# Reordering a pipelined graph-network, attention and expert kernel: the second inner product ahead of ranks and scores, the second norm a turn later, the silus in two pairs

## The chip, the cores and the metric

The kernel runs on one core of a Trainium2 chip. The metric is device time in microseconds (us) of one execution; each kernel is given as the median of its runs.

## The reference, cut to what matters

128 batches of 128 tokens with 128 features, float32. Two residual layers follow each other:

```
x1  = x  + gnn(layernorm(x), adj)           # agg = adj @ ln; h = agg @ W1 + b1 (512 wide)
                                            # h = silu(rmsnorm(h) * w);  out = h @ W2 + b2
ln2 = layernorm(x1)
x2  = ln2 + attention(rmsnorm(ln2))         # 4 heads, 2 key/value heads, rope, causal softmax
out = x1 + x2 + experts(rmsnorm(x2))        # 8 experts, the best 2 of each token, gated
```

The kernel works out the mean square of `h` without `h` itself, from `agg` and the Gram matrix of W1. It makes the attention's normed input `hn` in one step from x1, as (x1 - mean) * rstd2, and `ln2` as `hn` times a ratio. The router's logits are made of two parts: one from the values' product (`ln_logits`, scaled by that ratio) and one from the attention's projection.

## The kernel before, in words

**Two stages.** In the first, 32 groups of four batches go through the graph network, attention and the routing, and every token's row is scattered to two lists (two of eight experts) in memory by GpSimd's indirect DMAs, eight a group. In the second, 272 tiles of 128 rows go through the experts. The change touches the first stage alone.

**The first stage is a pipeline of turns, written out by hand.** Each engine has a list of steps with a stage letter, and runs the list once a turn, strictly in that order. In turn i, stage A works on group i, B on group i-1, C on i-2, D on i-3, and Z, which prepares, on group i+1. Turns -1 to 3 and 31 to 34 are written out; 4 to 30 are one hardware loop of 27 turns. Between engines only semaphores order the work. A wait stands in front of the step that needs it and holds up everything behind it on its engine.

**The steps that matter**, each with what it needs:

- TensorE (PE): `aggregate` (L1032), `probs_turn` (transposes of the probabilities, L1136), `gram_aggregate` (L1048), `hn_turn` (transposes of `hn`, L1100), `attend` (L1155), `rsum_turn` (L1165), `mean_square` (L1053), `keys` (L1105), `queries_values` (L1110, L1117), `project` (L1042), `spread` (L1063), `hidden_1` (the first two of four chunks of agg @ W1, L1074), `scores` (the mask's four products L1123, then 64 small ones L1128), `ranks` (L1184), `hidden_2` (the last two chunks, L1079), `gnn_out` (two products for the bias L1084, then h @ W2, L1089). The second chunk of `hidden_1` waits for `logits_done`, because its bank holds the projection until the logits are read; `ranks` waits for `chosen_done`.
- VectorE (DVE): `probsT_out` copies the transposed probabilities of heads 0 to 2 out of PSUM (L820), `norm_2` makes `hn` (L777), `gates` works out the two gates of a token in five small steps (L863 to L873), `ropes_k` and `ropes_q` (L785 to L798), `x2_out` (L764 to L769), `scale_hid` scales one chunk of h (L725), `choose` picks the two experts, `maxes` takes the row maxima of the scores, one head each (L807), `ranked`, and `x1_out`: for either half of the group the residual add (L739) and its statistics (L744), then means and variances.
- ScalarE (ACT): `exps` (L545, needs the maxima), copies out of PSUM (`agg_out`, `probsT_out` of head 3 L560, `rsum_widen`, `hnT_out`, `rsumT_out`, `v_out` L537, `rrms_out` L520), `norm_1` (ln1 of the next group, four Identity, L513), `x2_squares` (L586), `ln2_out` (four Copy of `hn`, L573), `silus` (four Silu, one a chunk, L525).
- GpSimd (POOL): `rstd_1` (four small steps for norm 1), `rrms_1` (needs `ms_done`), `ratio_2`, `add_epsilon`, `scatter` (eight indirect DMAs, L462), `rstd_2` (L417, needs the variances of `x1_out`, and `norm_2` needs it), `rrms_2`.

The functions that the change touches, and what calls them:

Of the kernel before, what the change touches and what calls it, by code (L numbers as in the profile page):

```python
# [8 lines left out]
ALU = mybir.AluOpType  # L9
ACT = mybir.ActivationFunctionType  # L10
# [3 lines left out]
PER_GROUP = 4  # L14
# [49 lines left out]
def gnn_attention_moe(nc, t):  # L64
    ctx = ExitStack()
    with ctx:
        def sb(name, shape, dt=F32):
            return ctx.enter_context(nc.sbuf_tensor(name, shape, dt))
# [75 lines left out]
        rstd2 = sb("rstd2", [128, PER_GROUP])  # L144
        ratio_parts = sb("ratio_parts", [128, 2, PER_GROUP])
        ratio2 = sb("ratio2", [128, PER_GROUP])
        ln2 = sb("ln2", [128, PER_GROUP, DIM])
        hn = sb("hn", [128, PER_GROUP, DIM])
# [69 lines left out]
        def S(name):  # L218

            if name not in sems:  # L220
                sems[name] = sem(name)
            return sems[name]
# [60 lines left out]
        def x1_of(g, lo=0, hi=COLS):  # L283
            return xs[:, bass.ds(g, 1), lo:hi].rearrange("p g n -> p (g n)")
# [76 lines left out]
        def _(pool):  # L361
# [57 lines left out]
            def ratio_2(b):  # L419

                pool.wait_ge(S("ln_var2_done"), b + 1)
                pool.wait_ge(S("rstd2_done"), b + 1)
                pool.tensor_tensor(ratio_parts[:, 1, :], var2[:, 1, :], rstd2[:], ALU.mult)
                pool.tensor_tensor(ratio_parts[:, 0, :], var2[:, 0, :], minus_half[:], ALU.pow
                                   ).then_inc(S("ratio_parts_done"), 1)
                pool.wait_ge(S("ratio_parts_done"), b + 1)
                pool.wait_ge(S("ln2_done"), b)
                pool.tensor_tensor(ratio2[:], ratio_parts[:, 0, :], ratio_parts[:, 1, :], ALU.mult
                                   ).then_inc(S("ratio2_done"), 1)

# [24 lines left out]
            def scatter(d):  # L455
# [4 lines left out]
                for k in range(CHOICES):  # L460
                    for n in range(PER_GROUP):
# [3 lines left out]

            pipelined(pool, [("D", tokens_step), ("D", sums_out), ("A", rrms_1), ("Z", rstd_1),
                             ("B", ratio_2), ("Z", add_epsilon), ("B", ln_logits_out), ("D", scatter), ("A", rstd_2),
                             ("C", rrms_2)],

# [22 lines left out]
        def _(act):  # L492
# [28 lines left out]

            def silus(a):
                for c in range(GNN_CHUNKS):
                    act.wait_ge(S("scaled_done"), 4 * a + c + 1)
                    act.activation(hid[:, c, :], hid[:, c, :], ACT.Silu, scale=rmsw[:, c:c + 1]  # L525
                                   ).then_inc(S("silu_done"), 1)

            def hnT_out(b):
# [27 lines left out]
            def probsT_out(c):  # L556

                act.wait_ge(S("pT_psum"), 4 * c + 4)
                act.wait_ge(S("y_psum"), c)
                act.copy(probsT[:, HEADS - 1, :], pb[HEADS][:]).then_inc(S("pT_last_done"), 1)  # L560

# [5 lines left out]

            def ln2_out(b):
                act.wait_ge(S("ratio2_done"), b + 1)
                act.wait_ge(S("hn_done"), b + 1)  # L570
                act.wait_ge(S("x2_done"), b)
                for n in range(PER_GROUP):
                    last = act.activation(ln2[:, n, :], hn[:, n, :], ACT.Copy, scale=ratio2[:, n:n + 1])  # L573
                last.then_inc(S("ln2_done"), 1)
# [21 lines left out]
            def numerators(d):  # L596
# [3 lines left out]

            pipelined(act, [("C", exps_1), ("A", agg_out), ("C", exps_2), ("C", probsT_out), ("C", rsum_widen), ("B", hnT_out),
                            ("D", numerators), ("D", flat_out), ("C", rsumT_out), ("B", v_out), ("A", rrms_out), ("Z", norm_1), ("C", x2_squares), ("B", ln2_out),
                            ("A", silus)], once={1: other_weights})


# [35 lines left out]
        def _(dve):  # L641
# [91 lines left out]

            def x1_out(a):

                for half in range(2):
                    x1 = x1_of(a, half * COLS // 2, (half + 1) * COLS // 2)
                    dve.wait_ge(S("gnn_psum"), 2 * a + half + 1)
                    dve.tensor_tensor(x1, pa[half][:, 0:COLS // 2], x1, ALU.add).then_inc(S("x1_done"), 1)  # L739
                    dve.wait_ge(S("x1_done"), 2 * a + half + 1)  # L740

                    dve.sem_inc(S("x1_seen"), 1)
                    for n in range(2 * half, 2 * half + 2):
                        last = dve.bn_stats(stats2[:, n, :], x1_of(a, n * DIM, (n + 1) * DIM))  # L744
                last.then_inc(S("stats2_done"), 1)
                dve.wait_ge(S("stats2_done"), a + 1)
                dve.sem_inc(S("stats2_seen"), 1)
                for n in range(PER_GROUP):
                    last = dve.bn_aggr(mv2[:, n, :], stats2[:, n, :])
                last.then_inc(S("mv2_done"), 1)  # L750

                dve.wait_ge(S("mv2_done"), a + 1)
                dve.wait_ge(S("ratio_parts_done"), a)
                dve.tensor_scalar(var2[:, 1, :], mv2[:, :, 1], 1.0 + RMS_EPS, RMS_EPS * LN_EPS, ALU.mult, ALU.add  # L754
                                  ).then_inc(S("var2_done"), 1)
                dve.tensor_scalar(var2[:, 0, :], mv2[:, :, 1], LN_EPS, None, ALU.add).then_inc(S("ln_var2_done"), 1)
# [15 lines left out]
            def norm_2(b):  # L772
                dve.wait_ge(S("rstd2_done"), b + 1)
                dve.wait_ge(S("hnT_psum"), b)
                dve.wait_ge(S("ln2_done"), b)
                for n in range(PER_GROUP):
                    last = dve.tensor_scalar(hn[:, n, :], x1_of(b, n * DIM, (n + 1) * DIM), mv2[:, n, 0:1],  # L777
                                             rstd2[:, n:n + 1], ALU.subtract, ALU.mult)
                last.then_inc(S("hn_done"), 1)
# [30 lines left out]
            def maxes_1(b):  # L810
                maxes(b, range(2))

            def maxes_2(b):
                maxes(b, range(2, HEADS))

# [8 lines left out]

            def probsT_out_2(c):

                dve.wait_ge(S("probs_done"), 4 * c + 4)
                dve.wait_ge(S("rsum_wide_done"), c)
                dve.reciprocal(rsum[:], prob_sums[:]).then_inc(S("rsum_done"), 1)
                probsT_out(c, range(2, HEADS - 1))  # L830

# [61 lines left out]
            def slots(d):  # L893
# [4 lines left out]

            pipelined(dve, [("C", probsT_out_1), ("B", norm_2), ("C", probsT_out_2), ("A", gram_product),
                            ("Z", stats_1), ("D", slots), ("A", ms_out), ("C", yT_out), ("B", ropes_k), ("D", gates),  # L900
                            ("B", ropes_q), ("C", x2_out), ("A", scale_hid_1), ("C", choose),
                            ("B", maxes_1), ("A", scale_hid_2), ("B", maxes_2), ("C", ranked), ("A", x1_out)],
                      once={0: gram_weights, 1: routing_tables})

# [94 lines left out]
        def _(pe):  # L999
# [94 lines left out]
            def hn_turn(b, c):  # L1094
                pe.wait_ge(S("hn_done"), b + 1)
                if c is not None:

                    pe.wait_ge(S("pT_done"), 3 * c + 1)
                for n in range(PER_GROUP):
                    last = pe.transpose(pb[1][:, cols(n)], hn[:, n, :], ident[:])  # L1100
                last.then_inc(S("hnT_psum"), 1)
# [17 lines left out]

            def scores(b):  # L1120
                pe.wait_ge(S("qk_done"), 2 * b + 2)
                for h in range(HEADS):
                    pe.matmul(pb[1 + h][:], ident_bf[:], mask_rows[:], start=True, stop=False)  # L1123
                for n in range(PER_GROUP):
                    for r in range(2):
                        for h in range(HEADS):
                            part = slice(32 * h, 32 * h + 32)
                            last = pe.matmul(pb[1 + h][:, cols(n)], rope_q[part, r, cols(n)], kT[part, cols(n)],  # L1128
                                             start=False, stop=(n == 3 and r == 1))
                last.then_inc(S("s_psum"), 1)  # L1130
# [14 lines left out]
            def attend(c, a):  # L1145
                pe.wait_ge(S("pT_done"), 3 * c + 3)
                pe.wait_ge(S("pT_last_done"), c + 1)
                pe.wait_ge(S("v_done"), c + 1)
# [20 lines left out]
            def ranks(d, a, b):  # L1169
# [10 lines left out]
                for n in range(PER_GROUP + 1):  # L1180
                    out = pb[0][:, LISTS * n:LISTS * (n + 1)]
                    terms = [(ones_bf, of[m]) for m in range(n)] + [(before_bf, of[n]) for _ in range(n < PER_GROUP)]
                    for m, (rows_of, ones_of) in enumerate(terms):
# [5 lines left out]
                           ("B", keys), ("Bc", queries_values), ("Ca", project),  # L1189
                           ("Ab", spread), ("Ac", hidden_1), ("B", scores), ("Cab", ranks), ("A", hidden_2),  # L1190
                           ("A", gnn_out)], once={0: gram_weights, 1: other_weights})
# [161 lines left out]
```

## Time and profile before

| | before |
|---|---|
| runs | 1489.41 us median of three (1488.57 to 1491.38) |
| the profiled execution | 1486.98 us, its span 1485.2 us |
| PE busy | 1356.8 us (91% of the span) |
| ACT, POOL, DVE busy | 1074.3, 994.4, 931.7 us |
| chain that ended last | PE 67%, DVE 14%, issue 10% |

The span covers both stages: the experts' first instruction starts at 882.77 us. The shares of busy time are means over both. For a change of the first stage one turn of the loop is the thing to read: who waits for whom in it, and how long it is from one `gnn_out` to the next. "Idle before, releaser" in a row is the time that the engine stood still ahead of it, and what ended that.

### The profile page before, as it was taken

The page shows a single profiled execution, that of the slowest core. Times are in us where ns is not written, and L with a number is a line of the kernel's source. Part 1 is how long each engine was busy: PE and PEld are TensorE (multiplying, and loading weights), DVE is VectorE, ACT ScalarE, POOL GpSimd, SP SyncE. Part 2 cuts the span into 40 slices and gives each one's busy share as a digit, 9 for nine tenths or more (in the row PEclk, how much of TensorE's full clock was granted, in tenths as well). Part 3 has the DMA queues.
Part 4 walks back from the last instruction along what each step waited for, and adds up shares of the span by engine and source line. Part 5 has one row for each costly group of instructions (what it writes and reads, how often), then busy time and mean ns, then how long its engine had stood idle before and what let it go on. Part 6 is the DMA issues. An engine that isn't in the chain of part 4 may idle for free.

```text
span 1485.2 us, 45871 instructions
## 1 busy us (share of the span) xinstructions
PE 1356.8 (91%) x12330; PEld 1119.8 (75%) x12363; DVE 931.7 (63%) x3184; ACT 1074.3 (72%) x2929; POOL 994.4 (67%) x1084
## 2 busy tenths in 40 slices
PE   6999899989989998998999739999999999999997
PEld 4666666666666666666666529999999999999996
DVE  4778787887878788787878734444444444444443
ACT  2687878788787878878787727777777677777774
POOL 2357666676766667676666556777777677776776
PEclk9999999999999999999999959999999999999998
DMA  2711111111111111111110124444444544444443
GB/s 97 242 39 60 47 43 64 43 59 43 60 46 44 63 43 61 43 59 45 45 62 29 36 72 61 64 61 61 64 61 61 74 63 61 63 63 61 62 64 38
DMA packets 124755, 90.13 MB, mean 61 GB/s; under 512 B 17328, under 2 KB 111664, under 8 KB 124464
## 3 DMA queue, kind: packets, MB, share of 16 engines
q0 software_dynamic: 47360, 35.16, 17.2%
q1 hardware_dynamic: 76496, 53.36, 12.3%
q10 hardware_dynamic: 864, 1.19, 0.2%
q8 instruction: 15, 0.25, 0.1%
q14 instruction: 20, 0.16, 0.0%
HBM read 41.88 MB, written 47.78 MB: 60 GB/s over the span
## 4 chain that ended last, share of the span: by engine, by line
PE 67%; DVE 14%; issue 10%; POOL 3%; ACT 3%; DVEq 1%; DMA 1%; SPq 1%; POOLq 0%; ACTq 0%
PE pb L1214 12%; PE pb L1219 11%; PE pa L1089 8%; PE pb L1227 6%; PE pa L1227 6%; PE pb L1128 4%; PE pa L1079 4%; PE pa L1074 2%; PE pb L1155 2%; PE pb L1105 2%; PE pa L1236 2%; PE pa L1053 2%; PE pb L1123 2%; ACT hid L525 2%; DVE hid L725 2%
## 5 line engine op out<-in xcount | busy, mean ns | idle before, releaser
L480 POOL DMA_INDIRECT out<-rope_q,token x272 | 423.5, 1557 | 169.4 <-issue 129.2
L618 ACT ACTIVATE hid<-w13e,attention_pack 128x768 f32 x272 | 254.5, 936 | 143.5 <-issue 134.4
L966 DVE TENSOR_TENSOR probsT<-pb,probsT 128x384 f32<-128x384 f32 x272 | 151.7, 558 | 284.5 <-ACT probsT L633 274.4
L462 POOL DMA_INDIRECT sorted<-rows,slot x256 | 249.4, 974 | 92.6 <-issue 88.0
L1214 PE MATMUL pb<-tokT,hid 128*128 128x128 f32 x1632 | 230.7, 278 | 1.4 <-ACT tokT L625 1.1
L1219 PE MATMUL pb<-tokT,hid 128*128 128x128 f32 x1632 | 227.3, 276 | 0.0
L1214 PEld LDWEIGHTS pb<-tokT,hid 128*128 128x128 f32 x1632 | 204.5, 192 | 6.8 <-issue 4.1
L1219 PEld LDWEIGHTS pb<-tokT,hid 128*128 128x128 f32 x1632 | 204.7, 193 | 0.0
L545 ACT ACTIVATE probs<-pb,neg_max 128x128 f32<-128x128 f32 x512 | 182.7, 407 | 0.7 <-DVE neg_max L807 0.3
L1089 PE MATMUL pa<-gnn_pack,hid 128*128 128x128 f32 x1024 | 122.8, 278 | 15.4 <-ACT hid L525 15.4
L1089 PEld LDWEIGHTS pa<-gnn_pack,hid 128*128 128x128 f32 x1024 | 116.7, 192 | 21.5 <-ACT hid L525 21.5
L633 ACT ACTIVATE probsT<-pb 128x384 f32<-128x384 f32 x272 | 128.3, 472 | 2.0 <-PE pb L1214 2.0
L545 ACT ACTIVATION_READ_ACCUMULATOR probs<-pb,neg_max 128x1 f32 x512 | 125.8, 246 | 0.0
L1227 PE MATMUL pb<-w2e,probsT 128*128 x816 | 113.4, 275 | 0.6 <-issue 0.6
L1227 PE MATMUL pa<-w2e,probsT 128*128 x816 | 113.4, 275 | 0.1
L725 DVE SCALAR_TENSOR_TENSOR hid<-pa,early_pack,rrms_cols 128x512 f32<-128x512 f32 x128 | 95.6, 748 | 26.4 <-PE pa L1074 20.7
L417 POOL TENSOR_TENSOR rstd<-var,minus_half 128x4 f32<-128x4 f32 x32 | 33.3, 1039 | 115.9 <-DVE var L754 115.9
L1227 PEld LDWEIGHTS pb<-w2e,probsT 128*128 128x128 f32 x816 | 101.8, 192 | 0.8 <-issue 0.8
L1227 PEld LDWEIGHTS pa<-w2e,probsT 128*128 128x128 f32 x816 | 101.8, 192 | 0.3 <-issue 0.3
L807 DVE TENSOR_REDUCE neg_max<-pb 128x4 f32<-128x512 f32 x128 | 82.0, 683 | 30.1 <-PE pb L1128 30.1
L537 ACT COPY v<-pb 128x288 f32<-128x288 f32 x32 | 12.8, 399 | 118.0 <-PE pb L1117 118.0
L1136 PEld LDWEIGHTS pb<-early_pack,probs 128*128 128x128 f32 x512 | 56.7, 143 | 45.3 <-ACT probs L545 45.3
(197 smaller groups left out, 2773.3 us busy)
## 6 DMA issues: line engine op xcount, KB each, us to landing
probs<-sorted SPq DMA_DIRECT2D x272, 66.0 KB, 2.0
xs<-in_x SPq DMA_DIRECT2D x32, 256.0 KB
adj_in<-in_adj SPq DMA_DIRECT2D x32, 256.0 KB
out<-xs SPq DMA_DIRECT2D x32, 256.0 KB
out<-rope_q,token POOLq DMA_INDIRECT x272, 3.3
sorted<-rows,slot POOLq DMA_INDIRECT x256, 2.3
w13e<-in_w13e SPq DMA_DIRECT2D x1, 3072.0 KB, 12.4
out<-zero_rows SPq DMA_DIRECT2D x1, 2048.0 KB
```

The costliest lines, as they stand in the source:

```text
L462: pool.indirect_dma_start(t["sorted"][:], bass.IndirectOffsetOnAxis(ap=slot[:, n, k:k + 1], axis=0), rows[:, n, :], None).then_inc(scatter ...
L480: pool.indirect_dma_start(t["out"][:], bass.IndirectOffsetOnAxis(ap=token[:, u:u + 1], axis=0), expert_out[:, u, :], None, compute_op=ALU. ...
L545: last = act.activation(probs[:, h, n * 128:(n + 1) * 128], pb[1 + h][:, n * 128:(n + 1) * 128], ACT.Exp, bias=neg_max[:, h, n:n + 1], acc ...
L618: act.activation(w13[:, u % 2, :], w13e[:, bass.ds(expert, 1), :].rearrange("p e n -> p (e n)"), ACT.Copy, scale=norm2[:, 0:1]).then_inc(S ...
L633: act.activation(act_g[:, u % 2, :], pb[u % 2][:, 0:HID_WIDE], ACT.Silu).then_inc(S("g_done"), 1)
L725: dve.scalar_tensor_tensor(hid[:, c, :], pa[c % 2][:], b1g[:, c:c + 1], rrms_cols[:], ALU.add, ALU.mult).then_inc(S("scaled_done"), 1)
L807: dve.tensor_reduce(neg_max[:, h, :], pb[1 + h][:].rearrange("p (b s) -> p b s", b=4), X_AXIS, ALU.max, negate=True).then_inc(S("max_done" ...
L966: dve.tensor_tensor(hhT[:, u % 2, :], pb[2 + u % 2][:, 0:HID_WIDE], act_g[:, u % 2, :], ALU.mult).then_inc(S("hh_done"), 1)
L1089: last = pe.matmul(pa[n // 2][:, cols(n % 2)], hid[:, c, cols(n)], w2g[:, c, :], start=False, stop=(n % 2 == 1 and c == GNN_CHUNKS - 1))
L1214: last = pe.matmul(pb[u % 2][:, cols(c)], w13[:, u % 2, cols(c)], tokT[:, u % 2, :], start=True, stop=True)
L1219: last = pe.matmul(pb[2 + u % 2][:, cols(c)], w13[:, u % 2, cols(HID_CHUNKS + c)], tokT[:, u % 2, :], start=True, stop=True)
L1227: last = pe.matmul((pb[4], pa[2])[u % 2][:, 0:DIM], hhT[:, u % 2, cols(c)], w2e[:, bass.ds(e, 1), c, :].rearrange("p e n -> p (e n)"), sta ...
```

## The change

PE: `scores` is split into `masks` (the mask's four products, with the wait for the rotated keys and queries) and `scores` (the 64 small ones). The order after `hidden_1` was `scores`, `ranks`, `hidden_2`, `gnn_out`; it becomes `masks`, `hidden_2`, `ranks`, `scores`, `gnn_out`.

DVE: `gates` moves ahead of `ms_out`, the second pair of chunks is scaled ahead of the maxima, `ranked` too; the maxima go three and one, with the first half of `x1_out` between them; head 2's copy of the transposed probabilities goes to ACT.

ACT: copies heads 2 and 3. `ln2_out` no longer scales `hn` in stage B but works on x1 in stage C, one turn later, as one Identity with scale and bias. It and `norm_1` move ahead of `v_out`. The silus come in two pairs, with `x2_squares` between them.

POOL: `rstd_1` ahead of `rrms_1`, `add_epsilon` ahead of `ratio_2`; `ratio_2` makes two more small arrays (the scale and the bias of `ln2_out`).

```diff
             def ratio_2(b):
                 pool.wait_ge(S("rstd2_done"), b + 1)
-                pool.tensor_tensor(ratio_parts[:, 1, :], var2[:, 1, :], rstd2[:], ALU.mult)
-                pool.tensor_tensor(ratio_parts[:, 0, :], var2[:, 0, :], minus_half[:], ALU.pow
-                                   ).then_inc(S("ratio_parts_done"), 1)
-                pool.wait_ge(S("ratio_parts_done"), b + 1)
                 pool.wait_ge(S("ln2_done"), b)
-                pool.tensor_tensor(ratio2[:], ratio_parts[:, 0, :], ratio_parts[:, 1, :], ALU.mult
-                                   ).then_inc(S("ratio2_done"), 1)
+                pool.tensor_tensor(var_rstd2[:], var2[:, 1, :], rstd2[:], ALU.mult)
+                pool.tensor_tensor(minus_mean2[:], zeros[:], mv2[:, :, 0], ALU.subtract)
+                pool.tensor_tensor(ln_rstd2[:], var2[:, 0, :], minus_half[:], ALU.pow).then_inc(S("ln_rstd2_done"), 1)
+                pool.wait_ge(S("ln_rstd2_done"), b + 1)
+                pool.tensor_tensor(ln_shift2[:], minus_mean2[:], ln_rstd2[:], ALU.mult)
+                pool.tensor_tensor(ratio2[:], ln_rstd2[:], var_rstd2[:], ALU.mult).then_inc(S("ratio2_done"), 1)
...
-            pipelined(pool, [("D", tokens_step), ("D", sums_out), ("A", rrms_1), ("Z", rstd_1),
-                             ("B", ratio_2), ("Z", add_epsilon), ("B", ln_logits_out), ("D", scatter), ("A", rstd_2),
+            pipelined(pool, [("D", tokens_step), ("D", sums_out), ("Z", rstd_1), ("A", rrms_1),
+                             ("Z", add_epsilon), ("B", ratio_2), ("B", ln_logits_out), ("D", scatter), ("A", rstd_2),
                              ("C", rrms_2)],
...
             def probsT_out(c):
-                act.wait_ge(S("pT_psum"), 4 * c + 4)
                 act.wait_ge(S("y_psum"), c)
-                act.copy(probsT[:, HEADS - 1, :], pb[HEADS][:]).then_inc(S("pT_last_done"), 1)
+                for h in range(2, HEADS):
+                    act.wait_ge(S("pT_psum"), 4 * c + h + 1)
+                    act.copy(probsT[:, h, :], pb[1 + h][:]).then_inc(S("pT_last_done"), 1)
...
-            def ln2_out(b):
-                act.wait_ge(S("ratio2_done"), b + 1)
-                act.wait_ge(S("hn_done"), b + 1)
-                act.wait_ge(S("x2_done"), b)
-                for n in range(PER_GROUP):
-                    last = act.activation(ln2[:, n, :], hn[:, n, :], ACT.Copy, scale=ratio2[:, n:n + 1])
+            def ln2_out(c):
+                act.wait_ge(S("ratio2_done"), c + 1)
+                act.wait_ge(S("x2_done"), c)
+                for n in range(PER_GROUP):
+                    last = act.activation(ln2[:, n, :], x1_of(c, n * DIM, (n + 1) * DIM), ACT.Identity,
+                                          scale=ln_rstd2[:, n:n + 1], bias=ln_shift2[:, n:n + 1])
                 last.then_inc(S("ln2_done"), 1)
...
-                            ("D", numerators), ("D", flat_out), ("C", rsumT_out), ("B", v_out), ("A", rrms_out), ("Z", norm_1), ("C", x2_squares), ("B", ln2_out),
-                            ("A", silus)], once={1: other_weights})
+                            ("D", numerators), ("D", flat_out), ("C", rsumT_out), ("C", ln2_out), ("Z", norm_1), ("B", v_out), ("A", rrms_out),
+                            ("A", silus_1), ("C", x2_squares), ("A", silus_2)], once={1: other_weights})
...
             def maxes_1(b):
-                maxes(b, range(2))
+                maxes(b, range(3))
 
             def maxes_2(b):
-                maxes(b, range(2, HEADS))
+                maxes(b, range(3, HEADS))
...
-            pipelined(dve, [("C", probsT_out_1), ("B", norm_2), ("C", probsT_out_2), ("A", gram_product),
-                            ("Z", stats_1), ("D", slots), ("A", ms_out), ("C", yT_out), ("B", ropes_k), ("D", gates),
+            pipelined(dve, [("C", probsT_out_1), ("B", norm_2), ("C", sums_inverse), ("A", gram_product),
+                            ("Z", stats_1), ("D", slots), ("D", gates), ("A", ms_out), ("C", yT_out), ("B", ropes_k),
                             ("B", ropes_q), ("C", x2_out), ("A", scale_hid_1), ("C", choose),
-                            ("B", maxes_1), ("A", scale_hid_2), ("B", maxes_2), ("C", ranked), ("A", x1_out)],
+                            ("A", scale_hid_2), ("C", ranked), ("B", maxes_1), ("A", x1_first), ("B", maxes_2),
+                            ("A", x1_second), ("A", stats_2)],
                       once={0: gram_weights, 1: routing_tables})
...
             def attend(c, a):
-                pe.wait_ge(S("pT_done"), 3 * c + 3)
-                pe.wait_ge(S("pT_last_done"), c + 1)
+                pe.wait_ge(S("pT_done"), 2 * c + 2)
+                pe.wait_ge(S("pT_last_done"), 2 * c + 2)
...
-                           ("Ab", spread), ("Ac", hidden_1), ("B", scores), ("Cab", ranks), ("A", hidden_2),
+                           ("Ab", spread), ("Ac", hidden_1), ("B", masks), ("A", hidden_2), ("Cab", ranks), ("B", scores),
                            ("A", gnn_out)], once={0: gram_weights, 1: other_weights})
```

`x1_first`, `x1_second` and `stats_2` are the two halves of `x1_out` and what stood behind them; `sums_inverse` is the reciprocal that stood in `probsT_out_2`. `norm_2` no longer waits for `ln2_done`.

## Rows read from the trace of the kernel before

**Rows 1.** Busy time in one stretch of 26 us: PE, PEld, DVE, ACT, POOL, clock, DMA.

```profile
476.00:502.00 26.00, 23.62 (x224) 16.54 (x225) 20.41 (x73) 20.20 (x66) 17.82 (x26) 1.00 0.16 51
```

**Rows 2.** Timeline of PE, one loop turn: start, us, line, idle before and releaser.

```profile
511.38 1.96 PE L1079 MATMUL pa<-agg,gnn_pack 128*128 128x512 f32 x4
...
514.19 0.28 PE L1084 MATMUL pa<-b_terms,sum_terms 128*128 128x256 bf16 x1 [0.57 <-DVE hid L725]
514.94 3.84 PE L1089 MATMUL pa<-gnn_pack,hid 128*128 128x128 f32 x32 [0.47 <-ACT hid L525]
...
523.57 0.65 PE L1100 MATMUL pb<-early_pack,hn 128*128 128x128 f32 x4 [0.47 <-DVE hn L777]
524.49 1.08 PE L1155 MATMUL pb<-probsT,v 128*32 128x128 f32 x32 [0.27 <-issue]
...
530.31 1.14 PE L1042 MATMUL pa<-attention_pack,yT 128*128 128x136 f32 x8
...
531.73 1.02 PE L1074 MATMUL pa<-agg,gnn_pack 128*128 128x512 f32 x2
533.07 1.12 PE L1074 MATMUL pa<-agg,gnn_pack 128*128 128x512 f32 x2 [0.32 <-DVE logits L769]
...
534.98 2.07 PE L1128 MATMUL pb<-kT,rope_q 32*128 32x128 f32 x64
...
540.91 3.84 PE L1089 MATMUL pa<-gnn_pack,hid 128*128 128x128 f32 x32 [0.47 <-ACT hid L525]
```

**Rows 3.** Timeline of PE, turn 1 (no logits yet) and turn 31 (written out).

```profile
40.99 1.88 PE L1074 MATMUL pa<-agg,gnn_pack 128*128 128x512 f32 x4
...
43.66 2.07 PE L1128 MATMUL pb<-kT,rope_q 32*128 32x128 f32 x64
...
808.81 0.66 PE L1100 MATMUL pb<-early_pack,hn 128*128 128x128 f32 x4
809.51 1.08 PE L1155 MATMUL pb<-probsT,v 128*32 128x128 f32 x32
```

**Rows 4.** Timeline of DVE in the same loop turn.

```profile
511.25 1.29 DVE L807 TENSOR_REDUCE neg_max<-pb 128x4 f32<-128x512 f32 x2 [0.92 <-PE pb L1128]
...
518.92 0.42 DVE L739 TENSOR_TENSOR xs<-pa,xs 128x256 f32 x1 [0.68 <-PE pa L1089]
...
526.99 0.28 DVE L716 TENSOR_SCALAR ms<-pa,ms_least,ms_base 128x4 f32<-128x4 f32 x1 [0.79 <-PE pa L1053]
...
530.10 0.19 DVE L863 TENSOR_REDUCE gate_sums<-numer 128x4 f32<-128x32 f32 x1
...
530.90 1.29 DVE L798 TENSOR_TENSOR rope_q<-pb,attention_pack 128x512 f32<-128x512 f32 x2
...
532.86 0.15 DVE L769 TENSOR_TENSOR logits<-pa,ln_logits 128x8 f32<-128x8 f32 x1
```

**Rows 5.** Timeline of ACT in the same loop turn and the one before it.

```profile
507.99 0.30 ACT L586 ACTIVATE x_sq<-x 128x128 f32<-128x128 f32 x1
...
509.59 1.26 ACT L573 ACTIVATE ln<-hn,ratio 128x128 f32<-128x128 f32 x4
...
510.87 1.28 ACT L525 ACT_TABLE_LOAD   x1
...
512.16 2.72 ACT L525 ACTIVATE hid<-hid,gnn_pack 128x512 f32<-128x512 f32 x4
...
530.51 0.40 ACT L537 COPY v<-pb 128x288 f32<-128x288 f32 x1 [3.73 <-PE pb L1117]
...
532.41 1.65 ACT L513 ACTIVATE ln<-xs,shift,rstd 128x128 f32 x4
```

**Rows 6.** Timeline of POOL in the same loop turn.

```profile
520.81 1.04 POOL L417 TENSOR_TENSOR rstd<-var,minus_half 128x4 f32<-128x4 f32 x1 [2.86 <-DVE var L754]
```

**Rows 7.** The page's groups by line: busy, mean ns, idle before and its releaser.

```profile
L480 POOL DMA_INDIRECT out<-rope_q,token x272 | 423.5, 1557 | 169.4 <-issue 129.2
...
L462 POOL DMA_INDIRECT sorted<-rows,slot x256 | 249.4, 974 | 92.6 <-issue 88.0
```

More of the change, by code:

```diff
@@ L144, in gnn_attention_moe @@
         rstd2 = sb("rstd2", [128, PER_GROUP])
-        ratio_parts = sb("ratio_parts", [128, 2, PER_GROUP])
+        var_rstd2 = sb("var_rstd2", [128, PER_GROUP])
         ratio2 = sb("ratio2", [128, PER_GROUP])
+        ln_rstd2 = sb("ln_rstd2", [128, PER_GROUP])
+        minus_mean2 = sb("minus_mean2", [128, PER_GROUP])
+        ln_shift2 = sb("ln_shift2", [128, PER_GROUP])
         ln2 = sb("ln2", [128, PER_GROUP, DIM])
@@ L520, in rrms_out, with silus @@
                 act.copy(rrms_cols[:], pb[0][:]).then_inc(S("rrms_cols_done"), 1)
-            def silus(a):
-                for c in range(GNN_CHUNKS):
+            def silus(a, chunks):
+                for c in chunks:
                     act.wait_ge(S("scaled_done"), 4 * a + c + 1)
@@ L526, in silus, with silus_1, silus_2 @@
                                    ).then_inc(S("silu_done"), 1)
+            def silus_1(a):
+                silus(a, range(2))
+            def silus_2(a):
+                silus(a, range(2, GNN_CHUNKS))
             def hnT_out(b):
@@ L732, in scale_hid_2, with x1_half, x1_first, x1_second @@
                 scale_hid(a, 2, 4)
[L734 to L745, printed above, removed]
+            def x1_half(a, half):
+                x1 = x1_of(a, half * COLS // 2, (half + 1) * COLS // 2)
+                dve.wait_ge(S("gnn_psum"), 2 * a + half + 1)
+                dve.tensor_tensor(x1, pa[half][:, 0:COLS // 2], x1, ALU.add).then_inc(S("x1_done"), 1)
+                dve.wait_ge(S("x1_done"), 2 * a + half + 1)
+                dve.sem_inc(S("x1_seen"), 1)
+                for n in range(2 * half, 2 * half + 2):
+                    last = dve.bn_stats(stats2[:, n, :], x1_of(a, n * DIM, (n + 1) * DIM))
+                return last
+            def x1_first(a):
+                x1_half(a, 0)
+            def x1_second(a):
+                x1_half(a, 1).then_inc(S("stats2_done"), 1)
+            def stats_2(a):
                 dve.wait_ge(S("stats2_done"), a + 1)
+                dve.wait_ge(S("ratio2_done"), a)
                 dve.sem_inc(S("stats2_seen"), 1)
@@ L752, in x1_out @@
                 dve.wait_ge(S("mv2_done"), a + 1)
-                dve.wait_ge(S("ratio_parts_done"), a)
                 dve.tensor_scalar(var2[:, 1, :], mv2[:, :, 1], 1.0 + RMS_EPS, RMS_EPS * LN_EPS, ALU.mult, ALU.add
@@ L774, in norm_2 @@
                 dve.wait_ge(S("hnT_psum"), b)
-                dve.wait_ge(S("ln2_done"), b)
                 for n in range(PER_GROUP):
@@ L823, in probsT_out_1, with sums_inverse @@
                 probsT_out(c, range(2))
-            def probsT_out_2(c):
+            def sums_inverse(c):
                 dve.wait_ge(S("probs_done"), 4 * c + 4)
@@ L829, in probsT_out_2 @@
                 dve.reciprocal(rsum[:], prob_sums[:]).then_inc(S("rsum_done"), 1)
-                probsT_out(c, range(2, HEADS - 1))
             def yT_out(c):
@@ L1096, in hn_turn @@
                 if c is not None:
-                    pe.wait_ge(S("pT_done"), 3 * c + 1)
+                    pe.wait_ge(S("pT_done"), 2 * c + 1)
                 for n in range(PER_GROUP):
@@ L1118, in queries_values, with masks @@
                 last.then_inc(S("v_psum"), 1)
-            def scores(b):
+            def masks(b):
                 pe.wait_ge(S("qk_done"), 2 * b + 2)
@@ L1123, in scores @@
                     pe.matmul(pb[1 + h][:], ident_bf[:], mask_rows[:], start=True, stop=False)
+            def scores(b):
                 for n in range(PER_GROUP):
```

## The prediction

> **What bounds the kernel now.** I read the busy times of a 26 us stretch in the middle of the first stage first. PE is busy for 23.62 us of it at a granted clock of 1.00, DVE, ACT and POOL for 17.8 to 20.4 [rows 1]. No engine is full. PE is nearest, and what it lacks can be had only where it waits. So PE's timeline comes next. From one `gnn_out` to the next it is 25.97 us (514.94 to 540.91). PE stands still for 0.57 and 0.47 us just ahead of `gnn_out`, 0.47 ahead of `hn_turn`, 0.27 ahead of `attend` and 0.32 ahead of the second chunk of `hidden_1` [rows 2]. A product that was held up also starts without its weights loaded ahead, so I price a wait by the span from start to start, against the same pair where nothing holds it, and not by the idle figure. Last I read DVE, ACT and POOL for the places where work can be put [rows 4 to 6]. They have 0.79 us ahead of `ms_out`, 0.68 ahead of the second half of `x1_out`, 3.73 ahead of `v_out` and 2.86 ahead of `rstd_2`.
>
> **The change part by part.** All times are on the trace's clock, in the turn that ends at 540.91.
>
> *The end of the turn.* Before, `hidden_2`, two scalings, a silu and `gnn_out` stand in a row: 511.38 to 514.94 is 3.56 us, and PE idles in it for DVE and then ACT [rows 2]. After, `ranks` and `scores` stand between, 2.37 us of PE work (534.98 to 511.38 + 25.97 = 537.35). PE then pays the four products alone, 1.88 us [rows 3], and a bias product of 0.28 [rows 2], 2.16 together: 1.40 us less.
>
> *The second chunk of `hidden_1`.* From the first chunk to the scores it is 3.25 us (531.73 to 534.98) with the wait for the logits [rows 2]. In turn 1, where no logits exist, it is 2.67 (40.99 to 43.66) [rows 3]. `gates` (0.80 us, 530.10 to 530.90) leaves the chain of keys, ropes and x2 and goes where DVE idles 0.79 us [rows 4]. The logits, now done at 533.01, could then be done at 532.21. The projection allows less: 530.31 + 1.14 = 531.45 [rows 2], and from the end of the ropes (532.19) to the logits it is 0.82 [rows 4], so with about 0.2 us between engines some 532.45. The second chunk can start at 531.73 + 0.94 (half of 1.88) = 532.67. It no longer waits, with 0.2 us to spare: 0.58 us less.
>
> *`attend`.* Head 2's copy goes from DVE, behind `norm_2`, to ACT, which has both copies done before `hn_turn`. From `hn_turn` to `attend` it is 0.92 us [rows 2], in turn 31, without a wait, 0.70 [rows 3]: 0.22 less.
>
> *`hn_turn` stays.* It waits for the chain of x1, statistics, variances, `rstd_2` and `norm_2`, 8.63 us after `gnn_out` starts (514.94 to 523.57) [rows 2], which the change leaves in place if DVE isn't late (below). Work that PE has ready earlier only waits here.
>
> Sum per turn: 1.40 + 0.58 + 0.22 = 2.20 us, a turn of 23.77.
>
> **What is costed at nothing, and its cover.**
> - *Order of the scalings.* `hidden_2` starts at 531.73 + 2.67 = 534.40, `ranks` at 536.28, `scores` at 536.65, `gnn_out` at about 538.93. `choose` ended 0.92 us ahead of the maxima of 511.25 [rows 4], at 510.33, which is 536.30 in this turn. It stands behind the second scaling, which comes 0.43 earlier with its product, so about 535.87, 0.4 ahead of `ranks`. The two scalings behind it (0.75 each by the groups by line) end at 537.4.
> - *Silus.* The table load (1.28) runs from about 532.5, when `rrms_out` ends. Silus take 0.68 each (2.72 / 4), the squares 1.60 (507.99 to 509.59) [rows 5]. The second silu ends at 535.25, the squares at 536.85, the last silu at 538.2, 0.7 us ahead of `gnn_out`. Without this cover each us late is a us of the turn.
> - *`ln2_out` and `norm_1`.* The Copy form takes 1.26, the Identity form with a bias 1.65 [rows 5]; that is 0.39 more. Together 3.30 us go into the 3.73 that ACT idles ahead of `v_out` [rows 5]. The scale and bias of `ln2_out` were made a turn ago. `norm_1` needs the shift by 530.51 - 1.65 = 528.86; POOL, with `rstd_1` moved ahead, has it at about 528.0. `v_out`, `spread` and `ln_logits_out` queue behind, so a later shift would delay PE.
> - *`rrms_1`* moves behind `rstd_1` and ends near 529.0; `spread` needs it after 531.
> - *Maxima.* The first starts 2.24 us after `scores` (511.25 less 534.98 - 25.97) [rows 2, 4], so just as `gnn_out` begins. Three at 0.65 end 1.9 us later, and the first half of x1 came 2.2 after `gnn_out`. The fourth goes into the 0.68 us that DVE waits for the second half [rows 4]. It fits with 0.03 to spare.
> - *The two more POOL steps* (0.2 us each) and a scatter that starts closer to the next `gnn_out` eat some 1.4 of the 2.86 us ahead of `rstd_2` [rows 6].
>
> *Square under Silu's table.* No row shows a Square between two Silus. From below it costs nothing: Identity, Copy and Square run after Exp without a load, and Copy after Silu in the second stage. From above it costs two loads of 1.28 [rows 5]. I take nothing, since the three plain functions behave alike so far.
>
> The Trainium skill (ScalarE: Activation LUTs, Rules for kernel authors) tells to do all functions of one table set before switching, and under What ACT_TABLE_LOAD costs it gives about 2.66 us for a switch with its drain. The trace has the load alone at 1.28 us, with the next Silu 0.01 us behind it [rows 5]; by the page's price the pair of silus would cost 5.3 us a turn, if Square belongs to another set.
>
> **The turns.** 27 turns of the loop at 2.20 are 59.4 us. Three full written-out turns (2, 3, 31) at 1.98, as `attend` doesn't wait there, are 5.9. I count the first turns as nothing: turn 1 gains about 1 at its end, and `rstd_1` ahead of `rrms_1` costs turn 0 about 0.8. The drain loses some 1.4, because in turn 32 `scores` now waits for `choose` and `ranks`. Together 63.9. The profiled execution took 1486.98 (span 1485.2), 2.4 below the median of 1489.41, so 1423 against it and **1425 us** against the median. A change under 0.2% (3 us) can't be told from none here.
>
> **The rivals.**
> 1. *DVE is late for x1.* The four maxima now all lie in the first 4 us of `gnn_out`, with 0.03 us to spare. If one of them pushes the second half back whole, `hn_turn` comes 0.65 later and PE has nothing to put there. 30 turns at 0.65 are 20 us: **1445**. For it: the thin margin. Against it: the first three have 0.3 us of room.
> 2. *The end of the turn fills again.* If the logits, the chosen experts or the last silu come 1 us later than walked above, PE stands ahead of `hidden_1`, `ranks` or `gnn_out`, and half to all of that returns: 1.2 us a turn stay, **1455**. For it: 0.2 and 0.4 us of slack. Against it: ACT has 0.7.
> 3. *Tables.* Square reloads and Silu again: 2.56 us on ACT, less the 0.7 of slack, is 1.86 of the 2.20. About 0.3 us a turn stay, less the drain: **1482**. By the page's price of a switch the sum would be 4.6 us a turn, beyond the gain.
> 4. *POOL becomes the bound (slower).* Without its waits POOL's turn is 21.5 us, with the two steps 21.9, inside 23.77. Its scatter is eight indirect DMAs at 0.97 and 0.3 between them [rows 7], 1.27 each. From 1.50 each POOL sets the turn, and from 1.78 the kernel is slower than before. The second stage's indirect DMAs take (423.5 + 129.2) / 272 = 2.03 [rows 7]. At that, POOL's turn is 28.0 and 30 turns lose 61 us: **1550**. For it: the same engine and kind of instruction. Against it: the change adds nothing to them, and the scatter's are evenly spaced now.
> 5. *More than walked:* `hn` comes earlier too, say 0.6 us a turn: **1407**.
>
> **How the numbers follow.** The forecast 0.60 (1417 to 1434: 0.3 us a turn either way), rival 1 0.16, rival 2 0.10, rival 3 0.05, rival 4 0.05, rival 5 0.04. The range that leaves less than 2 in 10 outside goes over the forecast and the first two rivals, 1410 to 1458. Faster by over 0.2%: all but rival 4 and half of rival 3, 0.92; within 0.2% 0.03; slower 0.05.
>
> **What would show it.** In the changed kernel's loop a turn of about 23.8 us between `gnn_out` starts. No idle of PE ahead of the second chunk of `hidden_1`, `hidden_2` to `ranks`, and `attend`; `hn_turn` still 8.6 us after `gnn_out`, with about 1 us of idle ahead of it, released by `hn`. One load of Silu's table and one of Exp's a turn. `v_out` without a 3.7 us wait. The second half of x1 about 4.0 us after `gnn_out`. POOL's idle ahead of `rstd_2` near 1.4 us. It would be wrong if PE's idle turned up ahead of `gnn_out` (released by the last silu), if `hn_turn` came later than 9 us, if `spread` waited for `v_out`, or if POOL had no idle left.

## The result, and the profile after

| | before | changed |
|---|---|---|
| median | 1489.3 us of 4 runs (1488.57 to 1491.38) | 1430.75 us of 4 runs (1429.28 to 1431.59) |
| ratio, 95% interval | | 0.9603 (0.9591 to 0.9615) |
| profiled execution, its span | 1486.98 us, 1485.2 us | 1429.28 us, 1427.5 us |
| a turn of the loop | 25.97 us | 24.15 us |

The forecast was 1425 us, 1410 to 1458. The change takes 58.6 us off, against 64 forecast. The spans' difference of 57.7 us can be laid out by the starts of `gnn_out`: turn 0 starts its own 0.56 later, turn 1 is 1.14 shorter, turns 2 to 31 together 54.03, the drain from the last `gnn_out` to the first expert's weights 2.27 (56.86 to 54.59), and 0.8 lies behind that.

PE's timeline of the changed kernel, one turn of the loop (start, duration, line, idle before and its releaser), to be held against [rows 2]:

```profile
506.83 3.74 PE L1105 MATMUL pa<-gnn_pack,hid 128*128 128x128 f32 x32
...
515.44 0.65 PE L1116 MATMUL pb<-early_pack,hn 128*128 128x128 f32 x4 [0.99 <-DVE hn L793]
516.02 1.08 PE L1173 MATMUL pb<-probsT,v 128*32 128x128 f32 x32
...
523.25 1.02 PE L1090 MATMUL pa<-agg,gnn_pack 128*128 128x512 f32 x2
524.78 1.13 PE L1090 MATMUL pa<-agg,gnn_pack 128*128 128x512 f32 x2 [0.50 <-DVE logits L786]
...
526.60 1.88 PE L1095 MATMUL pa<-agg,gnn_pack 128*128 128x512 f32 x4
528.32 0.17 PE L1202 MATMUL pb<-chosen,before_bf 128*128 128x16 bf16 x1
...
530.75 0.39 PE L1100 MATMUL pa<-b_terms,sum_terms 128*128 128x256 bf16 x2
530.98 3.74 PE L1105 MATMUL pa<-gnn_pack,hid 128*128 128x128 f32 x32
```

Cut into the same pieces, the two turns read:

| piece of PE's turn | before [rows 2] | changed | difference |
|---|---|---|---|
| `gnn_out` to `hn_turn` | 8.63 | 8.61 | -0.02 |
| `hn_turn` to `attend` | 0.92 | 0.58 | -0.34 |
| `attend` to the first chunk of `hidden_1` | 7.24 | 7.23 | -0.01 |
| `hidden_1` and masks | 3.25 | 3.35 | **+0.10** |
| `ranks` and `scores` | 2.37 | 2.43 | +0.06 |
| `hidden_2` and what stands between it and `gnn_out` | 3.56 | 1.95 | -1.61 |
| the turn | 25.97 | 24.15 | -1.82 |

Five of the six pieces came out within 0.21 us of the forecast. One did not: PE still waits for the logits ahead of the second chunk of `hidden_1`, 0.50 us now, 0.32 before. What makes them late is seen beside each other on DVE and POOL, in the same kernel:

```profile
519.29 1.01 POOL L405 TENSOR_TENSOR rrms<-ms,minus_half 128x4 f32<-128x4 f32 x1
519.48 0.69 DVE L801 TENSOR_TENSOR rope_k<-pb,attention_pack 128x512 f32<-128x512 f32 x1
520.21 2.37 DVE L807 TENSOR_TENSOR kT<-rope_k 64x512 f32<-64x512 f32 x2
520.26 1.76 POOL L384 TENSOR_TENSOR adj_eps<-adj_in,eps_ident 128x512 f32<-128x512 f32 x1
521.99 0.65 POOL L427 TENSOR_TENSOR var_rstd<-var,rstd 128x4 f32<-128x4 f32 x1
...
524.57 0.15 DVE L786 TENSOR_TENSOR logits<-pa,ln_logits 128x8 f32<-128x8 f32 x1
```

The two halves of kT take 2.37 us. Apart, an addition of that shape takes 0.69. POOL's `add_epsilon` starts 0.05 us behind the first half and takes 1.76, where it took 1.27 before. The next small POOL step takes 0.65 instead of 0.2. The work of these steps is as before. In the kernel before the two were apart:

```profile
528.68 1.39 DVE L791 TENSOR_TENSOR kT<-rope_k 64x512 f32<-64x512 f32 x2
528.77 1.46 POOL L395 TENSOR_TENSOR rstd<-var,minus_half 128x4 f32<-128x4 f32 x1
...
531.95 1.27 POOL L381 TENSOR_TENSOR adj_eps<-adj_in,eps_ident 128x512 f32<-128x512 f32 x1
```

There `add_epsilon` started 1.88 us after kT had ended, because `rstd_1` and then `ratio_2` stood ahead of it on POOL behind `rrms_1`. Both now stand elsewhere in POOL's order.

The covers, on DVE, POOL and ACT of the same turn (one row from each), against [rows 4 to 6]:

```profile
510.71 0.43 DVE L748 TENSOR_TENSOR xs<-pa,xs 128x256 f32 x1
...
512.66 1.04 POOL L420 TENSOR_TENSOR rstd<-var,minus_half 128x4 f32<-128x4 f32 x1 [1.19 <-DVE var L771]
...
522.04 0.40 ACT L546 COPY v<-pb 128x288 f32<-128x288 f32 x1 [0.47 <-PE pb L1133]
```

The second half of x1 starts 3.88 us after `gnn_out` (3.98 before, with its idle gone), so the fourth maximum fits. POOL still idles 1.19 us ahead of `rstd_2`. ACT's 3.73 us ahead of `v_out` are 0.47. And the table loads, from the groups by line and form, are as many as before (31 and 30 there too), so a Square between two Silus brings none:

```profile
L554 ACT ACT_TABLE_LOAD x31 | 39.8, 1283 | 0.5
L528 ACT ACT_TABLE_LOAD x30 | 38.5, 1283 | 0.5
```

### The profile page after: what moved, and what is told of

The parts are those of the page before. It is cut to its first block, busy times and chain, and to the rows that moved or that the text cites. A ratio compares the mean times of both kernels' runs of the same rounds, so it can differ in the third digit from the quotient of the medians.

```text
span 1427.5 us, 45925 instructions
## 1 busy us (share of the span) xinstructions
PE 1324.1 (93%) x12362; PEld 1123.7 (79%) x12363; DVE 940.3 (66%) x3152; ACT 1101.5 (77%) x2961; POOL 1018.4 (71%) x1148
## 3 DMA queue, kind: packets, MB, share of 16 engines
q10 hardware_dynamic: 864, 1.19, 0.2%
## 4 chain that ended last, share of the span: by engine, by line
PE 68%; DVE 14%; issue 11%; POOL 3%; DVEq 2%; DMA 1%; ACT 0%; POOLq 0%; ACTq 0%; SPq 0%
PE pb L1232 13%; PE pb L1237 12%; PE pb L1245 6%; PE pa L1245 6%; PE pa L1105 5%; PE pb L1146 4%; PE pa L1095 4%; PE pa L1090 3%; DVE rope_q L814 3%; PE pb L1173 2%; PE pb L1121 2%; PE pa L1254 2%; PE pb L1139 2%; DVE xs L748 2%; PE pa L1069 2%
## 5 line engine op out<-in xcount | busy, mean ns | idle before, releaser
L1105 PE MATMUL pa<-gnn_pack,hid 128*128 128x128 f32 x1024 | 119.7, 275 | 0.5 <-ACT hid L528 0.5
L528 ACT ACTIVATE hid<-hid,gnn_pack 128x512 f32<-128x512 f32 x128 | 88.5, 714 | 24.5 <-DVE hid L735 22.1
L635 ACT COPY tokT<-pa 128x128 f32<-128x128 f32 x272 | 72.4, 266 | 23.6 <-PE pa L1254 5.7
```

The costliest lines, as they stand in the source:

```text
L1105: last = pe.matmul(pa[n // 2][:, cols(n % 2)], hid[:, c, cols(n)], w2g[:, c, :], start=False, stop=(n % 2 == 1 and c == GNN_CHUNKS - 1))
```

## The experiments

The theory after the result: PE's order and ScalarE's queue both had to change for the end of the turn, and the logits are late because DVE and POOL now meet. Each kernel was timed beside the kernel before on the same chip; all ratios are to it.

**1. `add_epsilon` back behind `ratio_2`** in the changed kernel.

```diff
-                             ("Z", add_epsilon), ("B", ratio_2), ("B", ln_logits_out), ("D", scatter), ("A", rstd_2),
+                             ("B", ratio_2), ("Z", add_epsilon), ("B", ln_logits_out), ("D", scatter), ("A", rstd_2),
```

> The changed kernel with one step put back: POOL's add_epsilon behind ratio_2 again, all else as changed. Theory A: the logits are late in the changed kernel because add_epsilon (two operands in SBUF) now runs beside the second half of kT on DVE (two operands in SBUF too), and one holds up the other. Then the second kT takes 0.69 us again instead of 1.67, the logits come about 1 us earlier, PE's wait of 0.50 us ahead of the second chunk of hidden_1 goes, the turn falls from 24.15 to about 23.6, and the time from 1431 to about 1415. Rival B: the logits are late because ln2_out or the order of DVE's steps holds x2; then kT may change but the time stays within 3 us of 1431.

Measured: 1408.2 us, ratio 0.9451 (0.9435 to 0.9467), a turn of 23.38. PE, DVE and POOL of this kernel:

```profile
528.78 1.39 DVE L807 TENSOR_TENSOR kT<-rope_k 64x512 f32<-64x512 f32 x2
528.85 0.68 POOL L427 TENSOR_TENSOR var_rstd<-var,rstd 128x4 f32<-128x4 f32 x1
529.48 0.75 POOL L428 TENSOR_TENSOR minus_mean<-zeros,mv 128x4 f32<-128x4 f32 x1
...
531.57 1.27 POOL L384 TENSOR_TENSOR adj_eps<-adj_in,eps_ident 128x512 f32<-128x512 f32 x1
531.59 0.56 DVE L781 TENSOR_TENSOR x<-pa,ln 128x384 f32<-128x384 f32 x1
...
531.82 1.88 PE L1090 MATMUL pa<-agg,gnn_pack 128*128 128x512 f32 x4
...
534.41 1.88 PE L1095 MATMUL pa<-agg,gnn_pack 128*128 128x512 f32 x4
```

The four products of `hidden_1` now run in one piece. From its start to `hidden_2` it is 2.59 us (3.35 in the changed kernel), where the prediction had forecast 2.67. kT takes 1.39, `add_epsilon` 1.27, and beside it x2, which has one operand in PSUM, takes 0.56 (0.55 in the changed kernel, away from it). POOL's small steps are held beside kT now (0.68 and 0.75 instead of 0.2 each), where it costs nothing. Theory A holds, B falls. The gain was 7 us larger than expected: the expectation took off about the idle time of 0.50 us, while the stretch from `hidden_1` to `hidden_2` shrank by 0.76.

**2. POOL's order alone** in the kernel before.

```diff
-                             ("A", rrms_1), ("Z", rstd_1),
-                             ("B", ratio_2), ("Z", add_epsilon), ("B", ln_logits_out), ("D", scatter), ("A", rstd_2),
+                             ("Z", rstd_1), ("A", rrms_1),
+                             ("Z", add_epsilon), ("B", ratio_2), ("B", ln_logits_out), ("D", scatter), ("A", rstd_2),
```

> The kernel before with nothing of the change but POOL's order (rstd_1 ahead of rrms_1, add_epsilon ahead of ratio_2). Theory A: add_epsilon then falls beside kT here too, kT's second half takes about 1.0 us longer, and the keys, ropes, x2 and logits behind it are on PE's path in this kernel: the turn grows from 25.97 to about 27, the time from 1489 to about 1520. Rival B: POOL's order costs nothing by itself, 1489 within 3 us.

Measured: 1518.43 us, ratio 1.0192 (1.0175 to 1.0209), a turn of 26.95. DVE, POOL and PE of this kernel:

```profile
521.59 2.37 DVE L791 TENSOR_TENSOR kT<-rope_k 64x512 f32<-64x512 f32 x2
521.87 1.54 POOL L381 TENSOR_TENSOR adj_eps<-adj_in,eps_ident 128x512 f32<-128x512 f32 x1
...
526.95 1.13 PE L1074 MATMUL pa<-agg,gnn_pack 128*128 128x512 f32 x2 [1.29 <-DVE logits L769]
```

kT takes the same 2.37, the wait for the logits grows from 0.32 to 1.29, and all 0.98 us of it show in the turn. So the meeting adds the same 0.98 us to kT in either kernel, and here no other part of the change is near it. In the turn it costs 0.98 us here and 0.77 in the changed kernel (24.15 less 23.38). This run moves `rstd_1` as well as `add_epsilon`, and no run parts the two. By the kernel before's timeline both moves are needed: with `ratio_2` alone out of its way, `add_epsilon` would have started at about 530.46, behind kT's end at 530.07.

**3. PE's order alone** in the kernel before, with DVE's tail that belongs to it.

```diff
-                           ... ("B", scores), ("Cab", ranks), ("A", hidden_2),
+                           ... ("B", masks), ("A", hidden_2), ("Cab", ranks), ("B", scores),
...
-                            ("B", maxes_1), ("A", scale_hid_2), ("B", maxes_2), ("C", ranked), ("A", x1_out)],
+                            ("A", scale_hid_2), ("C", ranked), ("B", maxes_1), ("B", maxes_2), ("A", x1_out)],
```

> The kernel before with PE's new order alone (masks, hidden_2, ranks, scores, gnn_out) and the tail of DVE's order that goes with it (scalings and ranked ahead of the four maxima, x1 whole behind them). ScalarE as before: squares, ln2_out, then four silus in a row. Theory C: in the kernel before, the last silu is late for two reasons at once, DVE's last scaling and ACT's own queue, which runs without a gap from rrms_out to the last silu; with PE's order alone ACT still ends its last silu where it did, so gnn_out starts where it did: turn 25.9, time 1489 within 8 us. Rival D: the order on PE is what gives the 1.6 us at the end of the turn, and ScalarE's part only follows: turn 24.4, about 1441.

Measured: 1484.2 us, ratio 0.9958 (0.9942 to 0.9975), a turn of 25.80. PE and ACT of this kernel:

```profile
508.09 1.88 PE L1079 MATMUL pa<-agg,gnn_pack 128*128 128x512 f32 x4
...
510.03 1.28 ACT L525 ACT_TABLE_LOAD   x1
511.32 2.56 ACT L525 ACTIVATE hid<-hid,gnn_pack 128x512 f32<-128x512 f32 x4
...
512.23 0.39 PE L1084 MATMUL pa<-b_terms,sum_terms 128*128 128x256 bf16 x2
513.93 3.84 PE L1089 MATMUL pa<-gnn_pack,hid 128*128 128x128 f32 x32 [1.31 <-ACT hid L525]
```

PE starts on the bias 1.7 us ahead of `gnn_out` and then waits 1.31 for the last silu. The wait that the rows of before gave to DVE's scaling was ACT's as well: its four silus ran without a gap there too, 512.16 to 514.88 [rows 5]. Theory C holds, D falls.

**4. All but PE's order**: the changed kernel with PE's order put back.

```diff
-                           ... ("B", masks), ("A", hidden_2), ("Cab", ranks), ("B", scores),
+                           ... ("B", masks), ("B", scores), ("Cab", ranks), ("A", hidden_2),
```

> The changed kernel with PE's order put back (masks, scores, ranks, hidden_2, gnn_out), all else as changed. Theory C: hidden_2, the scaling and the last silu stand in a row again, 3.56 us instead of 1.95, so the turn is about 25.75 and the time about 1479; the rest of the change gives only attend's 0.34 less what the logits lose. Rival D': ScalarE's and DVE's parts carry most of the gain, and the time stays under 1450.

Measured: 1485.23 us, ratio 0.9966 (0.9953 to 0.9978), a turn of 25.89. PE and ACT:

```profile
537.11 2.07 PE L1146 MATMUL pb<-kT,rope_q 32*128 32x128 f32 x64
...
541.40 1.58 ACT L528 ACTIVATE hid<-hid,gnn_pack 128x512 f32<-128x512 f32 x2 [1.95 <-DVE hid L735]
...
542.28 0.28 PE L1100 MATMUL pa<-b_terms,sum_terms 128*128 128x256 bf16 x1 [0.57 <-DVE hid L735]
543.04 3.84 PE L1105 MATMUL pa<-gnn_pack,hid 128*128 128x128 f32 x32 [0.47 <-ACT hid L528]
```

Now ACT idles 1.95 us ahead of the last silus and PE waits as before the change. It came out 6 us above the figure expected: `hn_turn` starts 8.71 us behind `gnn_out` here (8.61 in the changed kernel), and from the first chunk of `hidden_1` to the scores it is 3.44.

The whole kernels don't compare the two halves alone, since this one has the meeting on kT and the shorter `attend` too. The stretch from behind the masks to `gnn_out` does: 5.93 us before (534.98 to 540.91), 5.84 in experiment 3 (508.09 to 513.93), 5.93 here (537.11 to 543.04), 4.38 in the changed kernel (526.60 to 530.98). Alone PE's order takes 0.09 us off it and the rest nothing; together they take off 1.55.

**5. `norm_2` between the copies** of heads 0 and 1, on top of experiment 1.

```diff
...
-            pipelined(dve, [("C", probsT_out_1), ("B", norm_2), ("C", sums_inverse), ...
+            pipelined(dve, [("C", probsT_out_0), ("B", norm_2), ("C", probsT_out_1), ("C", sums_inverse), ...
```

> add_epsilon back behind ratio_2, and norm_2 on DVE between the copies of heads 0 and 1 of the transposed probabilities instead of behind both. Theory E: hn_turn, for which PE still waits 0.98 us a turn, is held by DVE's second copy (0.65 us) ahead of norm_2, since rstd_2 is ready by then; with norm_2 first hn comes about 0.4 us earlier, attend then waits for the second copy, and the turn falls from 23.38 by 0.2 to 0.45, to about 1397 to 1403. Rival F: behind attend the projection and the logits hang on ACT (hnT_out, flat_out, rsumT_out in a row, then yT), which do not come earlier, so the wait moves ahead of project or hidden_1 and the time stays at 1408 within 3 us.

Measured: 1406.65 us, ratio 0.9445 (0.9429 to 0.9460), which can't be told from experiment 1; a turn of 23.25. PE:

```profile
523.03 0.65 PE L1119 MATMUL pb<-early_pack,hn 128*128 128x128 f32 x4 [0.74 <-DVE hn L793]
523.73 1.08 PE L1176 MATMUL pb<-probsT,v 128*32 128x128 f32 x32
```

PE's wait ahead of `hn_turn` falls from 0.98 to 0.74, and `attend` starts 0.70 us behind `hn_turn` instead of 0.58. So 0.13 us a turn are left, less than theory E wanted. Neither theory came out whole: E has the sign of the turn, F the time.

**6. The four silus together** behind the squares, in the changed kernel.

```diff
-                            ("A", silus_1), ("C", x2_squares), ("A", silus_2)], once={1: other_weights})
+                            ("C", x2_squares), ("A", silus_1), ("A", silus_2)], once={1: other_weights})
```

> The changed kernel with the four silus behind x2_squares again, all else as changed. Theory G: the pairs themselves are worth nothing. What freed ACT is that ln2_out and norm_1 have left the stretch between rrms_out and the silus; the squares end at about 1.6 us after x2, the table load behind them, and the last two silus wait for DVE's scalings anyway, so the last silu ends within 0.1 us of where it did and the time is 1431 within 3 us. Rival H: the pairs are what gets the last silu done in time; without them it is 1.4 us later, gnn_out waits about 0.7 us for it and the time is about 1450.

Measured: 1431.87 us, ratio 0.9611 (0.9597 to 0.9626), the changed kernel's. ACT and PE:

```profile
527.64 1.28 ACT L528 ACT_TABLE_LOAD   x1
528.93 2.56 ACT L528 ACTIVATE hid<-hid,gnn_pack 128x512 f32<-128x512 f32 x4
...
532.07 0.39 PE L1100 MATMUL pa<-b_terms,sum_terms 128*128 128x256 bf16 x2
532.30 3.74 PE L1105 MATMUL pa<-gnn_pack,hid 128*128 128x128 f32 x32
```

The last silu ends at 531.49, 0.8 us ahead of `gnn_out`, with the silus in one row. The pairs are worth nothing here; theory G holds. What is left to have freed ACT is that `ln2_out` and `norm_1` no longer stand between `rrms_out` and the silus; no run puts those two back, so this is read from the rows and not shown by itself.

**7. Head 2's copy back on DVE**, in the changed kernel.

```diff
-                for h in range(2, HEADS):
+                for h in range(3, HEADS):
...
                 dve.reciprocal(rsum[:], prob_sums[:]).then_inc(S("rsum_done"), 1)
+                probsT_out(c, range(2, HEADS - 1))
...
```

> The changed kernel with head 2's copy back on DVE behind the reciprocal. By the prediction's step the span from hn_turn to attend goes back from 0.58 to 0.92 us, 0.34 a turn, and the time to about 1441. Rival: the copy was hidden either way (ACT gains what DVE loses) and the time stays at 1431.

Measured: 1439.63 us, ratio 0.9668 (0.9653 to 0.9683), a turn of 24.44. PE waits ahead of `attend` again:

```profile
546.98 0.65 PE L1117 MATMUL pb<-early_pack,hn 128*128 128x128 f32 x4 [0.95 <-DVE hn L793]
547.90 1.08 PE L1174 MATMUL pb<-probsT,v 128*32 128x128 f32 x32 [0.27 <-issue]
```

0.92 us, as in [rows 2]. The copy's move is worth 0.29 us a turn, 9 us in all.

**8. The gates back behind the keys' ropes**, on top of experiment 1.

```diff
-                            ("Z", stats_1), ("D", slots), ("D", gates), ("A", ms_out), ("C", yT_out), ("B", ropes_k),
+                            ("Z", stats_1), ("D", slots), ("A", ms_out), ("C", yT_out), ("B", ropes_k), ("D", gates),
```

> add_epsilon back behind ratio_2, and the gates' five steps back between the keys' ropes and the queries' on DVE. By the prediction's step on the logits they come 0.8 us later, of which about 0.3 is slack once kT is not held: PE waits again ahead of the second chunk of hidden_1, the turn grows from 23.38 by 0.5 to 0.8, and the time is 1423 to 1432. Rival: with kT free the gates are covered, since x2 waits for the projection, and the time stays at 1408 within 3 us.

Measured: 1428.92 us, ratio 0.9596 (0.9581 to 0.9611), a turn of 23.97. PE:

```profile
522.21 1.13 PE L1090 MATMUL pa<-agg,gnn_pack 128*128 128x512 f32 x2 [0.32 <-DVE logits L786]
```

The wait of [rows 2] is back with the same 0.32 us. So the gates' move is worth 0.59 us a turn and 21 us where POOL leaves kT alone, and the changed kernel spent it on that meeting: experiment 8 has the turn without the gates' move and without the meeting, the changed kernel with both, and they differ by 0.18 us a turn.

## Why the prediction was right, and where one step of it was wrong

- *The end of the turn:* forecast 1.40 us less, measured 1.61 (3.56 to 1.95). The size was a little low, because the row taken for four products (1.88) is to the end of the last, while the next work starts 1.72 after their start (526.60 to 528.32). That ScalarE had to be early too was costed as a cover. Experiments 3 and 4 show that it is as needed as PE's order: either alone leaves the end of the turn as it was, within 0.09 us.
- *The second chunk of `hidden_1`:* forecast 0.58 less, measured 0.10 more. This is the step that failed. The walk to the logits took kT at the duration it had before. It looked at POOL's new order only for what waits for POOL, not for what runs beside it. `add_epsilon`, moved ahead of `ratio_2`, falls on kT and holds its second half by 0.98 us; the logits come that much later. Experiment 1 takes that one step back and gives the forecast's 2.67 us (2.59) and more; experiment 2 puts POOL's order alone into the kernel before and loses 29 us; experiment 8 shows that the gates' move itself does what was forecast.
- *`attend`:* forecast 0.22 less, measured 0.34. Turn 31, from which the figure came, has `attend` 0.70 us behind `hn_turn`; in the changed kernel it is 0.58. The prediction took turn 31 to have no wait there, but the load of `attend`'s weights in that turn waited 0.28 us for DVE's copy. Experiment 7 confirms the move of the copy with 0.29. The weight load of turn 31 in the kernel before:

```profile
809.51 0.81 PEld L1155 LDWEIGHTS pb<-probsT,v 128*32 128x32 f32 x32 [0.28 <-DVE probsT L820]
```

- *`hn_turn` stays:* 8.63 forecast, 8.61 measured, with 0.99 us of idle ahead of it, as forecast. Rival 1 did not come: the maxima fit.
- *Covers:* POOL's idle ahead of `rstd_2` 1.19 (forecast 1.4), `v_out` without its long wait, the last silu in time. Rival 4 did not come: the scatter's DMAs take 0.97 us each as before.
- *Square:* the same 30 and 31 loads. The rule of the Trainium skill (ScalarE: Activation LUTs, Rules for kernel authors) to finish one table set before another is not touched by this trace, since Square brings no load between two Silus here.
- *First turns and drain:* turn 0 lost 0.56 (walked: about 0.8) and turn 1 gained 1.14 (about 1). The drain gained 2.27 instead of losing 1.4. `scores` do come later there, 18.04 us after the last `gnn_out` against 16.98, but what follows is 3.3 us shorter. In experiment 6, whose turns are the changed kernel's, the drain is 55.95 us, so only about 0.9 of the 2.27 comes with it; where the rest is from stays open.

Rival 2 named the place, the logits, as one of three, but not the cause; it would have given 1455, and larger gains elsewhere made up for part of it. The total came out 5.75 us above the forecast, and that it is so near is in part luck. Over 30 turns the failed step lost some 20 us (0.68 a turn). The undersized steps gave back 10 (0.21 and 0.12 a turn), and the drain, the first turns and the tail some 5 that the forecast did not have. The best version here is the changed kernel with `add_epsilon` behind `ratio_2`, 1408.2 us; experiment 5 on top of it can't be told from it.

## What to carry to other kernels

When work is moved in time on GpSimd, look not only for who waits for it but for what VectorE does in that moment: two operations that had not met before can take the time that each of them was to save. A stall with one engine's name in the profile may have a second engine right behind it; count each engine's own queue up to the stalled instruction, because then only both changes together pay. And after a change that did well, read every piece of the new turn against the forecast: the one piece that moved the other way was worth 22 us more.

## What the runs showed of the hardware

An addition on VectorE with both operands in SBUF (64 x 512, 0.69 us) and one on GpSimd with both in SBUF (128 x 512, 1.27 us) did not run side by side here. Started 0.05 us apart, they took turns: first the half of kT that had begun, then `add_epsilon`, which ended at 522.02, then the second half, which ended at 522.58, 0.56 later. An addition on VectorE with one operand in PSUM (x2, 0.56 us) ran beside the same GpSimd addition with neither longer.

The Trainium skill (SBUF — State Buffer, SBUF: two separate sides) says that VectorE and GpSimd share one pair of ports, that a VectorE operation with two SBUF inputs takes it against a GpSimd operation that reads SBUF, and that whichever starts first keeps it for the whole instruction. The traces agree: 2.37 us for the two halves of kT in the changed kernel and in experiment 2, 1.39 in experiment 1. One row does not fit the last point. In the kernel before, GpSimd's `rstd` (a power over 128 x 4, both operands in SBUF) started 0.09 us behind the first half of kT and took 1.46 us, against 1.01 for the same step in the changed kernel, away from kT. The 0.45 us more fit a hold by the first half. But the second half of kT began while `rstd` was still running and took no more than its 0.69: the small step did not keep VectorE out to its end, as `add_epsilon` did. There the measurement decides.
